# The first ten steps of an alignment wave turned during the load stage, and its step 0 between the last two stores

**Trace summary.** How to read it: one execution, slowest core, us unless ns; L and a number is a source line. 1 busy time by engine, 2 the same in 40 slices (tenths; PEclk the granted TensorE clock), 3 DMA queues, 4 the chain that set the end, 5 groups by cost and what they waited for, 6 DMA issues and landing times.

```text
span 293.1 us, 4064 instructions
## 1 busy us (share of the span) xinstructions
PE 228.2 (78%) x1230; PEld 135.4 (46%) x1230; DVE 191.9 (65%) x926; ACT 144.3 (49%) x298; POOL 34.6 (12%) x35
## 2 busy tenths in 40 slices
PE   7799979878777560000079999999999999999995
PEld 7565638444442230000059964623333695545454
DVE  7588988999999968888887976901122555231125
ACT  5676959567556450000044836775544455344330
POOL 7699930000010000000000000000000000000000
PEclk9999995999999996555559999999999999999999
DMA  5999708000000016000000000000000000340001
GB/s 147 234 218 224 182 7 279 1 3 0 0 1 1 0 52 238 1 0 0 1 0 1 2 2 0 0 2 0 0 0 2 1 2 1 121 132 0 0 0 34
DMA packets 19204, 13.86 MB, mean 47 GB/s; under 512 B 1893, under 2 KB 17006, under 8 KB 19182
## 3 DMA queue, kind: packets, MB, share of 16 engines
q1 hardware_dynamic: 19182, 13.60, 17.6%
HBM read 13.35 MB, written 0.24 MB: 46 GB/s over the span
## 4 chain that ended last, share of the span: by engine, by line
PE 52%; DVE 33%; SPq 5%; issue 3%; ACT 2%; DMA 2%; DVEq 0%
DVE region_w L1157 9%; PE ps L959 7%; PE ps L969 7%; PE ps L867 6%; PE ps L856 5%; DVE xsq_s L1178 5%; SPq L380 5%; PE ps L792 4%; DVE xsq_s L1172 4%; PE ps L659 3%; DVE region_w L1149 3%; DVE xsq_s L1171 3%; DVE region_x L1152 3%; DVE region_x L1141 2%; DMA ctx_n<-in_ctx_dram 2%
## 5 line engine op out<-in xcount | busy, mean ns | idle before, releaser
L781 PE MATMUL ps<-keys_x,ones 128*100 128x344 f32 x4 | 2.6, 799 | 41.3 <-ACT keys_x L584 41.3
L647 ACT ACTIVATE region_x<-ps,b_t 128x448 f32<-128x448 f32 x32 | 19.8, 633 | 21.5 <-PE ps L959 19.2
L463 POOL TENSOR_TENSOR region_x<-ctx_n 100x1280 f32<-100x1280 f32 x12 | 27.8, 2320 | 5.2 <-DVE bb_n L1085 3.7
L630 ACT ACTIVATE region_d<-ps,d_inv 128x512 f32<-128x512 f32 x32 | 20.1, 684 | 16.5 <-PE ps L856 16.5
L1157 DVE TENSOR_TENSOR_SCAN region_w<-region_x,region_w 128x100 f32<-128x100 f32 x50 | 21.3, 427 | 3.5 <-ACT region_w L554 1.2
L1295 DVE SCALAR_TENSOR_TENSOR region_d<-ps,b_t,region_d 128x448 f32<-128x448 f32 x7 | 4.8, 684 | 28.0 <-PE ps L969 28.0
L1178 DVE CUSTOM_DVE_ANT_0 xsq_s<-xsq_s,region_x 128x101 f32<-128x101 f32 x70 | 18.6, 265 | 5.9 <-ACT region_x L571 2.0
L959 PE MATMUL ps<-xt_s,region_x 128*128 128x448 f32 x56 | 22.3, 541 | 0.0
L969 PE MATMUL ps<-region_x,region_w 128*128 128x448 f32 x56 | 22.2, 539 | 0.0
L560 ACT ACTIVATE region_x<-region_x,tiny 128x500 bf16<-128x500 bf16 (+2 forms) x15 | 10.3, 683 | 22.3 <-DVE region_x L1141 22.3
L584 ACT ACTIVATE keys_x<-keys,lane_sel 128x43 f32<-128x43 f32 x8 | 1.9, 317 | 38.9 <-DVE keys L1178 38.9
(11 more groups left out here) (193 smaller groups left out, 476.8 us busy)
## 6 DMA issues: line engine op xcount, KB each, us to landing
ctx_n<-in_ctx_dram SPq DMA_DIRECT2D x24, 240.0 KB
region_x<-in_L_ffn_W_dram SPq DMA_DIRECT2D x1, 2048.0 KB, 9.3
region_d<-wt_rows SPq DMA_DIRECT2D x8, 224.0 KB, 4.5
w_s<-in_L_ffn_w_dram SPq DMA_DIRECT2D x2, 256.0 KB, 4.5
ctx_n<-in_ctx_dram SPq DMA_DIRECT2D x24, 10.0 KB
se_n<-n_L_ffn_slot_embeds_dram SPq DMA_DIRECT2D x1, 256.0 KB, 6.4
x_s<-in_x_dram SPq DMA_DIRECT2D x2, 112.0 KB
out_dram<-x_s SPq DMA_DIRECT2D x4, 56.0 KB
```

The costliest lines, as they stand in the source:

```text
L463: g.tensor_tensor(squares[0:N, u % 2, :, :, :], rows, rows, ALU.mult).then_inc(sq_up, 1)
L630: a.activation(h_s[:, n % NHR, :], bank(H_BANKS[n % 4]), ACT.Gelu, scale=d_inv[:, k, 2 * t + h:2 * t + h + 1]).then_inc(h_up, 1)
L647: a.activation(tokens(ht_s[:, e % 2, q, :]), bank(hidden_bank(n))[:, 0:B * S].rearrange("p (b s) -> p b s", b=B), ACT.Gelu, bias=b1_t[:, n ...
```

**Old kernel.**

- time, median of 3 (lowest to highest): 295.24 us (294.68 to 295.56)
- profiled execution: time, span: 295.14 us, 293.1 us
- busy PE, DVE, ACT, POOL: 228.2 us (78%), 191.9 us (65%), 144.3 us (49%), 34.6 us (12%)
- mean granted TensorE clock: 0.918
- load stage, wave, path back: to about 43.4 us, to about 105.4 us, to about 146.6 us

**Reference program.**

```python
def _pairwise_euclidean(a, b):
    aa = jnp.sum(a * a, axis=-1)[:, None]
    bb = jnp.sum(b * b, axis=-1)[None, :]
    ab = a @ b.T
    return jnp.sqrt(jnp.maximum(aa + bb - 2.0 * ab, 0.0))

def _dtw_cost(D):                       # D: 1500 x 56, for each batch
    row0 = jnp.cumsum(D[0])
    ...
            r = d_ij + jnp.minimum(jnp.minimum(up, left), diag)
    ...
# then the cheapest path is followed back, and the rows on it are summed per token
x = x + jnp.tanh(g_xattn[0]) * _L0_xattn_ref(ctx_1024, _layernorm(x, axis=-1))
x = x + jnp.tanh(g_ffn[0]) * _L0_ffn_ref(...)
x = x + jnp.tanh(g_xattn[1]) * _L1_xattn_ref(_layernorm(x, axis=-1), ctx_1024, ...)
x = x + jnp.tanh(g_ffn[1]) * _L1_ffn_ref(...)
```

**Patch.** The first ten steps form two groups of five, and both are turned into bank 7 from inside the loop over units: steps 0 to 4 at unit 7, steps 5 to 9 behind the last unit's products. ScalarE takes their roots in its loop over units. VectorE does step 0 between the stores of the last two units, and then steps 1 to 69. The squares move to where the weights of the moves will lie, so the copy of the hops into these weights moves from before the stores to behind them. ScalarE's work on the slot embeddings and VectorE's on their scales move up by one unit. The loop of the wave starts at the third group, and its lags drop by one, as there is one group fewer.

```diff
-    DSPANS = [(0, 1), (1, DG)] + [(n, n + DG) for n in range(DG, STEPS, DG)]
+    DSPANS = [(n, n + DG) for n in range(0, STEPS, DG)]
+    EARLY = 2
+    EARLY_AT = 7
...
-        squares = region_x[:, 3536:3536 + 4 * TC * D].rearrange("p (r h c d) -> p r h c d", r=2, h=2, d=D)
+        squares = region_x[:, 0:4 * TC * D].rearrange("p (r h c d) -> p r h c d", r=2, h=2, d=D)
...
-        SIGN_LAG, EXIT_LAG, WEIGH_LAG = 4, 5, 6
+        SIGN_LAG, EXIT_LAG, WEIGH_LAG = 3, 4, 5
...
 # ScalarE
+            def distances(n, at):
+                act.wait_ge(dist_ps, n + 1)
+                s0, s1 = DSPANS[n]
+                rows = cost[:, 1 + s0:1 + s1, 1:R]
+                a.activation(rows, spread(at, s1 - s0), ACT.Relu).then_inc(relu_up, 1)
+                act.wait_ge(relu_up, n + 1)
+                a.activation(rows, rows, ACT.Sqrt).then_inc(dist_up, 1)
...
             for u in range(UN + 1):
...
+                if u == EARLY_AT + 2:
+                    distances(0, 7)
+                if u == UN:
+                    distances(1, 7)
-                if u == 8:
+                if u == 7:
...
             for n in range(WEIGH_LAG + NSP):
-                if n < ND:
-                    act.wait_ge(dist_ps, n + 1)
...
+                if EARLY <= n < ND:
+                    distances(n, n % 3)
...
+                    if m == 0:
+                        act.wait_ge(aa_pool, UN)
...
 # TensorE
+            def step_rows(n, at):
+                s0, s1 = DSPANS[n]
+                pe.wait_ge(prod_up, min(2 * UN, 2 * PAIRS * (n + 1)))
+                for s in range(s0, s1):
+                    last = T.transpose(bank(at)[:, (s - s0) * N:(s - s0 + 1) * N], prod[0:N, :, s],
+                                       ident[0:N, 0:N])
+                last.then_inc(dist_ps, 1)
...
             for u in range(UN + 2):
...
+                if u == EARLY_AT:
+                    step_rows(0, 7)
+                if u == UN + 1:
+                    pe.wait_ge(relu_up, 1)
+                    step_rows(1, 7)
...
             for n in range(WEIGH_LAG + NSP):
-                if n < ND:
-                    if n >= 3:
+                if EARLY <= n < ND:
+                    if n >= EARLY + 3:
                         pe.wait_ge(relu_up, n - 2)
...
+                    step_rows(n, n % 3)
...
 # VectorE
-            v.tensor_copy(move_w[:, :, 0:1], hop[:, None, 0:1].to_broadcast([P, STEPS, 1])).then_inc(own_side, 1)
...
             for u in range(UN + 2):
                 if u >= 2:
                     store_products(u - 2)
                 if u < UN:
                     add_squares(u)
-                if u == 10:
+                if u == 9:
                     slot_scales()
+                if u == UN:
+                    dve.wait_ge(prod_ps, UN)
+                    wave_step(0)
+            v.tensor_copy(move_w[:, :, 0:1], hop[:, None, 0:1].to_broadcast([P, STEPS, 1])).then_inc(own_side, 1)
+            for s in range(1, STEPS):
+                wave_step(s)
```

More of the change, by code:

```diff
@@ L63, in gated_stack @@
     DG = 5
-    DSPANS = [(0, 1), (1, DG)] + [(n, n + DG) for n in range(DG, STEPS, DG)]
+    DSPANS = [(n, n + DG) for n in range(0, STEPS, DG)]
+    EARLY = 2
+    EARLY_AT = 7
+    assert DG * EARLY <= 2 * TC and DG <= TC
     ND = len(DSPANS)
@@ L707, in weights_by_feature @@
                 pe.wait_ge(small_in, SMALL_ALL)
+                pe.wait_ge(relu_up, EARLY)
                 for h in range(2):
@@ L1119, in slot_scales @@
                 v.reciprocal(se_r[:, :], se_r[:, :]).then_inc(se_inv, 1)
[L1121 to L1127, removed]
-                if u == 10:
-                    slot_scales()
             from_above = [i if i % LPB == 0 else i - 1 for i in range(32)]
@@ L1142, in side, with wave_step @@
                                 ALU.subtract).then_inc(gap_up, 1)
-            dve.wait_ge(prod_ps, UN)
-            for s in range(STEPS):
+            def wave_step(s):
                 if s >= 1:
@@ L1160, in _ @@
                 side(s)
+            dve.wait_ge(dve_c, done[0])
+            dve.wait_ge(pads, 3)
+            for u in range(UN + 2):
+                if u >= 2:
+                    store_products(u - 2)
+                if u < UN:
+                    add_squares(u)
+                if u == 9:
+                    slot_scales()
+                if u == UN:
[4 more added lines that the diff above has]
+                wave_step(s)
             dve.wait_ge(exit_ps, (STEPS - 2 * DG) // DG)
```

**Estimate beforehand.** The prediction took VectorE's path from the last store into the wave as the bound. Its terms, -1.2 us for the wait removed and +0.3 for added transposes, sum to -0.9: 294.3 us, range 293.6 to 295.2.

**Effect.** The kernel needs nearly the same time, 0.4% less.

| | before | after |
|---|---|---|
| time, median of 20 runs each (lowest to highest) | 295.37 us (294.68 to 296.08) | 294.15 us (293.39 to 295.06) |
| ratio, 95% interval | | 0.996 (0.9951 to 0.9969) |
| span of the profiled execution | 293.1 us | 292.0 us |
| step 1 of the wave scans at | 45.66 us | 44.46 us |
| from there to the end of the span | 247.44 us | 247.54 us |

The kernel became 1.2 us faster (0.9 to 1.4 us by the interval of the ratio). All of it is there when step 1 scans: 45.66 - 44.46 = 1.20 us. What comes behind takes as long as before.

A forecast was written before the change was run, and what follows sets the result against it.

The forecast's parts named there:

- the path runs from the last store through the turn and the roots into step 1: Load stage's handover to the wave: last store ends 43.39 us, step 1 scans 45.66; everything behind shifts with step 1.
- step 0 between the last two units' stores: End of load stage: a step of 0.86 us fills 0.45 idle, so the last store moves by about 0.4.
- the last store, the copy of the hops and the way to the scan: Before step 1: store ends near 43.8, copy 0.33, shuffle and minimum some 0.4; scan near 44.5, 1.2 us earlier.
- the five early transposes: Load stage, TensorE full: added transposes, taking 0.82 us in the wave, of which 0.3 us stays as a cost.
- the slot scales, moved up by a unit: VectorE's chain at 38.51, 0.62 us there: leaving it gives back about 0.5 of the transposes' 0.82 us.
- the second group of five: End of load stage: the second five transposes run where TensorE waits for stores, at no cost.
- the load stage could lose its rhythm: Load stage: transposes and ScalarE's extra passes make it end some 2 us later, time 296.2 us; chance of slower 0.07.

**Why the prediction was right, and where a step of it was not.**

The kernel went from 295.37 to 294.15 us, ratio 0.996 (0.9951 to 0.9969). **The main cause** is that step 1 of the wave no longer waits for TensorE's turn and ScalarE's roots behind the last store: from the start of the last store to step 1's scan it was 45.66 - 42.59 = 3.07 us and is now 44.46 - 43.23 = 1.23, which is 1.84 us less. Two prices stand against it: 0.40 us for step 0, now ahead of the last store, and 0.30 us for five transposes in the full load stage. With 0.03 us between the stores of units 9 and 10, and 0.09 us that the context of unit 6 landed earlier (it opens the last stretch of the load stage, and came up to 0.5 us apart in profiles of kernels that are alike up to there), the balance is -1.84 + 0.40 + 0.30 + 0.03 - 0.09 = -1.20 us. About 0.15 of the 1.84 can be the clock's: in the profile before, TensorE's granted clock averaged 0.68 in the turn, and in a variant of the kernel before (slot scales a unit earlier) it stayed at 1.00 there and the same distance was 45.19 - 42.27 = 2.92 us.

- *That the path runs from the last store through the turn and the roots into step 1, and that the rest shifts with step 1.* Right. From step 1's scan to the end the kernels take 247.44 and 247.54 us, and the 1.2 us that VectorE's scans had waited for the roots are gone from its waits.
- *That step 0 between the last two units' stores costs a step less the idle there, about 0.4 us.* Right: the stores are 1.64 us apart instead of 1.24. With the step put behind the last store, the kernel took 294.53 us, and step 1 scanned 0.44 us later.
- *That the last store, the copy of the hops and the way to the scan take 0.80, 0.33 and some 0.4 us, one behind the other.* This term was mis-sized, by 0.3 us: they take 1.23 from the store's start to the scan. In these profiles VectorE starts an instruction that nothing holds before the one ahead of it has ended. The copy began 0.71 us after the pair of stores of 0.80, and the shuffle 0.11 us after the start of the copy of 0.33. That is why the gain is 1.2 and not the 0.9 us of the sum.
- *That the five early transposes are paid where TensorE is full, at up to 0.82 us, and that 0.3 us of it stays.* The price is there and the remainder was right, but by luck, as both terms behind it were off: counted from the start of unit 6, the store of unit 9 came 0.30 us later than before. The gross price was 0.65 us on the chain, where the next transposes start before the five, busy for 0.81, have ended. Made twice, the transposes moved step 1 by another 0.58 us and the kernel to 294.57 us.
- *That the slot scales, moved up by a unit, give the difference back.* This reason failed. With the scales put back, the changed kernel took 293.93 us, and step 1 scanned 20.80 us after the start of unit 6 instead of 20.85: the move is worth nothing there. On the kernel before, the same move alone brought the last store 0.38 us closer to the start of unit 6 (295.13 us, ratio 0.9988, 0.9978 to 0.9997). The two statements belong together: before the change, the scales held VectorE behind TensorE at the store of unit 9, so TensorE could be later there for nothing. This room was about 0.4 us, as the move alone brought that store from 15.56 to 15.16 us after the start of unit 6. The transposes used it up, and the scales then fitted in at either place.
- *That the second group of five costs nothing, as TensorE waits for stores there.* Right: its first weight load started at 42.66 us, behind the last unit's transposes, and steps 1 to 9 scanned without a wait for it.
- *That on the other side the load stage could lose its rhythm and end 2 us later.* It did not: the last store started 43.23 - 42.59 = 0.64 us later, the 0.40 and 0.30 us above with the two small terms.

**What to carry to other kernels.**

Where one engine hands over to another at the end of a stage, look for work of the next stage whose inputs are complete early, and put it into the idle time that the last items of the old stage leave; the price is the work's own time less that idle. Work put onto an engine that is full costs its whole time, unless another engine is already late at the next meeting point; so two changes that each fill or free the same slack don't add up, and each has to be tried with and without the other. A sum over instructions of one engine goes by the distances from start to start, not by durations: here the sum of durations was 0.3 us too long.

**What was not expected of the hardware.**

One VectorE instruction, a maximum on 128 x 4 elements, is the first of the two of the slot scales. It took 0.69 us in the kernel before, 0.70 there with the scales moved a unit earlier alone, 0.16 in the changed kernel, and 0.33 there with the scales put back. The timeline shows when GpSimd's squares end, in the kernel before:

```profile
36.78 2.32 POOL L463 TENSOR_TENSOR region_x<-ctx_n 100x1280 f32<-100x1280 f32 x1
38.43 0.69 DVE L1118 TENSOR_SCALAR se_r<-se_r 128x4 f32<-128x4 f32 x1
```

and in the changed kernel:

```profile
34.35 2.32 POOL L466 TENSOR_TENSOR region_x<-ctx_n 100x1280 f32<-100x1280 f32 x1
36.59 0.16 DVE L1139 TENSOR_SCALAR se_r<-se_r 128x4 f32<-128x4 f32 x1
36.84 2.32 POOL L466 TENSOR_TENSOR region_x<-ctx_n 100x1280 f32<-100x1280 f32 x1 [0.18 <-DVE aa_n L1115]
```

Before, it ends at 39.12 us, and GpSimd's instruction at 39.10. With the scales moved alone it ends at 36.69 us, with GpSimd's at 36.67; with them put back at 39.13, with GpSimd's at 39.10. In the changed kernel it falls where GpSimd's instruction ends at 36.67 and the next starts only at 36.84, and it takes 0.16. In two more variants of the changed kernel, with step 0 behind the last store and with the early transposes made twice, it again falls at the end of GpSimd's instruction and takes 0.16. So in each of the six its end follows that of GpSimd's instruction by 0.02 to 0.09 us, as if it could not finish while GpSimd runs. The Trainium skill, SBUF — State Buffer, section Who interferes with whom, says that `tensor_scalar` can enter a mode in which it shares a port pair with GpSimd, and that the one to come second is blocked until the other has finished. These six ends agree with it, though no run here took GpSimd's work away to show the cause. If it is the cause, up to 0.69 - 0.16 = 0.53 us of the scales' price in the kernel before was waiting for GpSimd.
